# Decoder layer on one core: tokens and context handed in turned, the first norm's roots spread by TensorE, biases in one tile, and a new order of the loop

### What is the reference?

```python
x = x + attn(layernorm(x))             # h = x @ w_in.T + b_in; state = sigmoid(a)*state + b*h; y @ w_out.T + b_out
x = x + xattn(layernorm(x), ctx, mask) # softmax(x @ ctx.T * mask) * mask, renormalised, @ ctx; relu(. @ map_W.T + map_b)
x = x + ffn(layernorm(x))              # router keeps the top 96 of 128 tokens: gelu(x @ w_block); the others pass through
```

### What was edited?

kernel() lays out the inputs anew: tokens as (group, token, sequence, feature) and once more turned, context turned, the three weight matrices turned. In the loop:

- The context is loaded turned, and the mask is multiplied in by a tile of the mask's rows, loaded for each group from a scratch copy in DRAM by a broadcast. The context's turn on TensorE and its copy on ScalarE are gone.
- The first norm's roots are spread over a tile by TensorE (four transposes of broadcast columns), copied by ScalarE, and multiplied into the turned tokens by GpSimd. Centring is folded into w_in. The normed tile, its centring and its turn are gone.
- The biases b_in and b_out become one tile, which GpSimd adds to the tokens; the bf16 product that put b_out into PSUM is gone.
- The map's bias is added as VectorE scales the attended rows, now in four instructions; ScalarE applies relu, GpSimd adds the result to the tokens, where VectorE did both in one.
- The negated maximum is kept in PSUM rather than in SBUF.
- A group takes two iterations more; every engine has a new order; loads have three buffers in place of two; each load and store moves longer rows.

```diff
-    FIRST, LAST = 0, NG + 5
+    FIRST, LAST = 0, NG + 7
+        peak = s_ps[:, J * Q:J * Q + J]
...
+            def load_mask_rows(g):
+                if has(g):
+                    wait_slot(sp, masked_ready, g, UL)
+                    if g == 0:
+                        sp.wait_ge(mask_stored, 16)
+                    rows = masks[:, J * g:J * (g + 1)].rearrange("c b q -> c (b q)").unsqueeze(1)
+                    sp.dma_start(mask_all[:, g % UL], rows.broadcast_to([COPIES, P // COPIES, J * Q])
+                                 ).then_inc(mask_loaded[g % UL], 16)
...
             for g in range(2, NG):
-                load(g)
+                load_tokens(g + 1)
+                load_context(g)
+                load_mask_rows(g)
+                load_turned(g + 1)
...
+            def scale_turned(g):
+                nc.gpsimd.tensor_tensor(flat(xTs[:, g % U]), flat(xT_in[:, g % UL]), flat(root_all[:, g % UL]),
+                                        ALU.mult).then_inc(xTs_ready, 1)
+            def mask_context(g):
+                nc.gpsimd.tensor_tensor(flat(c_masked[:, g % U]), flat(cT_in[:, g % UL]), flat(mask_all[:, g % UL]),
+                                        ALU.mult).then_inc(masked_ready, 1)
+            def add_bias(g):
+                nc.gpsimd.tensor_tensor(xs[:, g], xs[:, g], bias[:].unsqueeze(1).broadcast_to([P, J, D]),
+                                        ALU.add).then_inc(biased, 1)
+            def sum_x2(g):
+                wait_group(pool, att_clipped, g)
+                nc.gpsimd.tensor_tensor(xs[:, g], att[:, g % U], xs[:, g], ALU.add).then_inc(x2_ready, 1)
...
             for kk in range(FIRST, LAST + 1):        # GpSimd
-                mask_context(kk - 1)
-                norm1(kk - 1)
-                add_map_b(kk - 4)
-                centre2(kk - 2)
-                centre1(kk)
+                centre2(kk - 4)
+                sum_x2(kk - 6)
+                mask_context(kk - 2)
+                add_bias(kk - 3)
+                scale_turned(kk - 2)
...
+            def copy_roots(g):
+                nc.scalar.activation(flat(root_all[:, g % UL]), flat(h_ps[:]), ACT.Copy).then_inc(root_ready, 1)
+            def clip_attended(g):
+                nc.scalar.activation(flat(att[:, g % U]), flat(att[:, g % U]), ACT.Relu).then_inc(att_clipped, 1)
...
             for kk in range(FIRST, LAST + 1):        # ScalarE
-                copy_x1(kk - 3)
-                copy_x2(kk - 6)
-                copy_context(kk - 2)
-                norm3(kk - 5)
-                exponentials(kk - 3)
-                copy_x(kk - 1)
-                copy_gate(kk - 6)
-                copy_mapped(kk - 2)
-                copy_probs(kk - 3)
-                guess(kk - 2)
+                copy_x2(kk - 8)
+                guess(kk - 4)
+                copy_mapped(kk - 3)
+                clip_attended(kk - 6)
+                copy_x1(kk - 4)
+                norm3(kk - 7)
+                copy_probs(kk - 5)
+                copy_gate(kk - 8)
+                copy_roots(kk - 2)
+                exponentials(kk - 4)
...
+                wait_slot(dve, x2_ready, g)
+                for j in range(J):
+                    last = nc.vector.scalar_tensor_tensor(att[:, g % U, j], wide_view[:, j, 0:D], inv[:, g % V, j:j + 1],
+                                                          mapb_all[:], ALU.mult, ALU.add)
...
             for kk in range(FIRST, LAST + 1):        # VectorE
-                stats1(kk)
-                scan(kk - 2)
-                newton(kk - 3)
-                invert(kk - 4)
-                scale_attended(kk - 4)
-                maximum(kk - 3)
-                sum_x1(kk - 2)
-                stats2(kk - 2)
-                sum_x2(kk - 4)
-                stats3(kk - 4)
+                invert(kk - 6)
+                scale_attended(kk - 6)
+                newton(kk - 4)
+                scan(kk - 3)
+                stats1(kk)
+                stats3(kk - 6)
+                maximum(kk - 4)
+                sum_x1(kk - 3)
+                stats2(kk - 3)
...
+            def turn_roots(g):
+                wait_slot(pe, y_ready, g, 1)
+                wait_root(pe, rstd_ready, g, LN1)
+                for j in range(J):
+                    last = nc.tensor.transpose(h_ps[:, j], stat(rstd, g, LN1)[:, j:j + 1].broadcast_to([P, P]), ident[:])
+                last.then_inc(roots_turned, 1)
...
-                nc.tensor.matmul(flat(o_ps[:]), ones_bf[:, 0:S], flat(bout_parts[:]), start=True, stop=False)
...
             for kk in range(FIRST, LAST + 1):        # TensorE
-                turn_x1(kk - 3)
-                attend(kk - 4, kk - 7)
-                turn_context(kk - 2)
-                scores(kk - 3)
-                output_product(kk - 2)
-                feed_forward(kk - 6, kk - 4)
-                turn_x(kk - 1)
-                map_context(kk - 2)
-                turn_x2(kk - 5)
-                turn_probs(kk - 3)
-                input_product(kk - 1)
+                input_product(kk - 3)
+                turn_x1(kk - 4)
+                feed_forward(kk - 8, kk - 6)
+                turn_probs(kk - 5)
+                scores(kk - 4)
+                turn_roots(kk - 2)
+                output_product(kk - 3)
+                turn_x2(kk - 7)
+                attend(kk - 5, kk - 8)
+                map_context(kk - 2)
```

More of the change, by code:

```diff
@@ L15 @@
 U = 2
-V = 4
+UL = 3
+COPIES = 4
+V = 8
+LEAD = 2
+TRAIL = 3
 EPS = 1e-5
@@ L20, with decoder_layer @@
 CAPACITY = 0.75
[L23 to L26, removed]
+def decoder_layer(nc: bass.Bass, x, xT, cT, mask, maskT_dram, w_inT_dram, b_in, a, b, w_outT_dram, b_out, map_WT, map_b, w_router,
+                  w_block, masks, out):
+    NG, S, _, D = x.shape
+    Q = cT.shape[3]
+    B = NG * J
     DROP = S - max(1, int(S * CAPACITY))
@@ L59, in decoder_layer @@
         decay_row = sb("decay_row", [P, J, S])
+        bias_scan = sb("bias_scan", [P, S])
+        bout_all = sb("bout_all", [P, P])
+        bias = sb("bias", [P, P])
         mapb_all = sb("mapb_all", [P, P])
@@ L126, in decoder_layer @@
         b_in_loaded = sem("b_in_loaded")
[L127 to L130, removed]
+        bout_loaded = sem("bout_loaded")
         mapb_loaded = sem("mapb_loaded")
         block_loaded = sem("block_loaded")
+        mask_columns_loaded = sem("mask_columns_loaded")
+        mask_nat_loaded = sem("mask_nat_loaded")
+        mask_cast = sem("mask_cast")
+        mask_stored = sem("mask_stored")
         setup_dve = sem("setup_dve")
-        filled = sem("filled")
-        w_in_scaled = sem("w_in_scaled")
-        mask_cast = sem("mask_cast")
-        bias_made = sem("bias_made")
[L138 to L149, removed]
+        ones_made = sem("ones_made")
+        exp_done = sem("exp_done")
+        decay_ready = sem("decay_ready")
+        decay_made = sem("decay_made")
+        w_in_centred = sem("w_in_centred")
+        w_in_copied = sem("w_in_copied")
+        w_out_scaled = sem("w_out_scaled")
+        bias_scanned = sem("bias_scanned")
+        bias_projected = sem("bias_projected")
+        bias_made = sem("bias_made")
+        columns_made = sem("columns_made")
+        x_loaded = [sem(f"x_loaded{s}") for s in range(UL)]
+        xT_loaded = [sem(f"xT_loaded{s}") for s in range(UL)]
+        cT_loaded = [sem(f"cT_loaded{s}") for s in range(UL)]
+        mask_loaded = [sem(f"mask_loaded{s}") for s in range(UL)]
+        root_ready = sem("root_ready")
         bn1_done = sem("bn1_done")
@@ L157, in decoder_layer @@
         shift_ready = sem("shift_ready")
[L158 to L161, removed]
+        roots_turned = sem("roots_turned")
+        xTs_ready = sem("xTs_ready")
+        biased = sem("biased")
         h_done = sem("h_done")
@@ L252, in _, with load_mask, store_mask, load_bias @@
         def _(sp):
[L253 to L260, removed]
+            def load_mask():
+                sp.dma_start(mask_int[:], mask).then_inc(mask_nat_loaded, 16)
+            def store_mask():
+                sp.wait_ge(mask_cast, 1)
+                sp.dma_start(masks.rearrange("c b q -> b c q"), mask_nat[:].unsqueeze(1).broadcast_to([B, COPIES, Q])).then_inc(mask_stored, 16)
+            def load_bias():
+                sp.dma_start(w_outT[:], w_outT_dram).then_inc(w_out_loaded, 16)
+                sp.dma_start(bout_all[:], b_out.rearrange("(o d) -> o d", o=1).broadcast_to([P, D])).then_inc(bout_loaded, 16)
+            def load_map():
+                sp.dma_start(mapWT[:], map_WT).then_inc(map_loaded, 16)
+                sp.dma_start(mask_turned_int[:], maskT_dram).then_inc(mask_columns_loaded, 16)
+            def load_rest():
                 sp.dma_start(mapb_all[:], map_b.rearrange("(o d) -> o d", o=1).broadcast_to([P, D])).then_inc(mapb_loaded, 16)
@@ L263, in load_later, with load_tokens @@
                 sp.dma_start(block_in[:, D:D + 1], w_router.rearrange("(d o) -> d o", o=1)).then_inc(block_loaded, 16)
-            def load(g):
```

(173 more changed lines are left out.)

269 lines of the change are left out of this document (96 added, 173 removed).

### What does the profiler show before the change?

How to read it: one execution, slowest core, us unless ns; L and a number is a source line. 1 busy time by engine, 2 the same in 40 slices (tenths; PEclk the granted TensorE clock), 3 DMA queues, 4 the chain that set the end, 5 groups by cost and what they waited for, 6 DMA issues and landing times.

```text
span 187.0 us, 3178 instructions
## 1 busy us (share of the span) xinstructions
PE 138.2 (74%) x1016; PEld 121.3 (65%) x1016; DVE 156.9 (84%) x353; ACT 125.1 (67%) x293; POOL 99.0 (53%) x98
## 2 busy tenths in 40 slices
PE   0038899798999999999999999999987664400000
PEld 0023878786989889898898988989886553400000
DVE  0489678999999999999999999989888782589990
ACT  2112147578798988989889898898998737593000
POOL 4453286586775868758687586775342092100000
PEclk9999999999999999999999999999999667555555
DMA  5900421503404033040330404100000000136737
GB/s 136 209 6 0 109 74 40 109 22 88 108 5 110 9 103 90 19 113 10 102 98 14 109 14 98 53 4 2 0 2 4 0 0 0 45 104 187 214 123 224
DMA packets 26085, 12.87 MB, mean 69 GB/s; under 512 B 1363, under 2 KB 26070, under 8 KB 26070
## 3 DMA queue, kind: packets, MB, share of 16 engines
q1 hardware_dynamic: 25494, 12.49, 25.1%
q10 hardware_dynamic: 576, 0.20, 0.6%
HBM read 8.49 MB, written 4.19 MB: 68 GB/s over the span
## 4 chain that ended last, share of the span: by engine, by line
PE 57%; DVE 25%; ACT 5%; issue 5%; DMA 2%; SPq 2%; DVEq 1%; POOL 1%
PE wide L834 7%; PE o_ps L801 7%; PE h_ps L789 7%; PE wide L850 6%; PE s_ps L820 6%; PE m_ps L811 6%; PE p_ps L748 4%; DVE gate L662 3%; PE h_ps L748 3%; PE s_ps L748 3%; DVE bn L579 3%; PE t_ps L748 3%; DVE yT L559 3%; PE m_ps L748 2%; DVE gate L670 2%
## 5 line engine op out<-in xcount | busy, mean ns | idle before, releaser
L579 DVE BATCH_NORM_STATS2 bn<-xs 128x6 f32<-128x256 f32 x96 | 35.5, 421 | 7.6 <-DMA xs<-in_x 6.4
L325 POOL TENSOR_TENSOR xn<-xs,bn 128x512 f32<-128x512 f32 x16 | 21.9, 1370 | 24.8 <-DVE bn L579 24.8
L427 ACT ACTIVATE probs<-s_ps,negmax,rstd 128x120 f32<-128x120 f32 x64 | 23.6, 450 | 11.3 <-DVE negmax L617 11.3
L453 ACT ACTIVATE xn<-xs,shift,rstd 128x128 f32<-128x128 f32 x64 | 26.2, 482 | 1.6 <-DVE shift L552 1.5
L344 POOL TENSOR_TENSOR att<-att,mapb_all 128x512 f32<-128x512 f32 x16 | 20.3, 1268 | 12.0 <-DVE att L573 12.0
L316 POOL TENSOR_TENSOR xn<-xn,rstd 128x512 f32<-128x512 f32 x16 | 16.7, 1042 | 12.9 <-DVE rstd L550 12.9
L850 PE MATMUL wide<-block_in,xn3T 128*128 128x129 f32 x128 | 19.1, 297 | 5.2 <-ACT xn3T L443 4.2
L559 DVE TENSOR_TENSOR_SCAN yT<-decay_row,h_ps 128x512 f32<-128x512 f32 x16 | 19.4, 1210 | 2.6 <-PE h_ps L789 2.6
L850 PEld LDWEIGHTS wide<-block_in,xn3T 128*128 128x128 f32 x128 | 17.2, 209 | 6.1 <-ACT gate L449 2.7
L834 PE MATMUL wide<-c_mapped,probsT 120*128 120x129 f32 x128 | 18.7, 291 | 0.8 <-ACT probsT L436 0.8
L801 PEld LDWEIGHTS o_ps<-w_outT,yT 128*128 128x128 f32 x128 | 17.6, 200 | 1.9 <-DVE yT L559 1.4
(11 more groups left out here) (93 smaller groups left out, 296.9 us busy)
## 6 DMA issues: line engine op xcount, KB each, us to landing
xs<-in_x SPq DMA_DIRECT2D x16, 256.0 KB, 3.5
out<-gate SPq DMA_DIRECT2D x8, 512.0 KB, 3.2
c_in<-in_ctx SPq DMA_DIRECT2D x16, 240.0 KB, 3.3
w_nat<-in_L_attn_w_in ACTq DMA_DIRECT2D x1, 64.0 KB, 2.6
w_nat<-in_L_attn_w_out ACTq DMA_DIRECT2D x1, 64.0 KB, 4.2
w_nat<-in_L_xattn_map_W ACTq DMA_DIRECT2D x1, 64.0 KB, 4.1
mapb_all<-in_L_xattn_map_b SPq DMA_DIRECT2D x1, 64.0 KB, 3.8
block_in<-in_L_ffn_w_block SPq DMA_DIRECT2D x1, 64.0 KB, 3.2
```

What stands on the lines that cost most here:

```text
L325: nc.gpsimd.tensor_tensor(xn2[:, g % U], xs[:, g], mean.unsqueeze(2).broadcast_to([P, J, D]), ALU.subtract).then_inc(xn2_ready, 1)
L427: last = nc.scalar.activation(probs[:, g % U, j], s_view[:, j], ACT.Exp, bias=negmax[:, g % V, j:j + 1], scale=stat(rstd, g, LN2)[:, j:j + 1])
L453: last = nc.scalar.activation(dst[:, j], xs[:, g, j], ACT.Identity, bias=stat(shift, g, which)[:, j:j + 1], scale=stat(rstd, g, which)[:, ...
L579: last = nc.vector.bn_stats(pair, xs[:, g, j:j + 2].rearrange("p j d -> p d j"))
```

### How fast was the old version?

| | before |
|---|---|
| median of 3 runs | 189.18 us (186.52 to 215.32) |
| the profiled execution: its time / its span | 188.8 us / 187.0 us |
| PE, DVE, ACT, POOL busy | 138.2, 156.9, 125.1, 99.0 us |

### Faster or slower?

| | before | after |
|---|---|---|
| median | 189.23 us (186.52 to 215.32, 4 runs) | 205.39 us (204.85 to 207.16, 4 runs) |
| the profiled execution: its time / its span | 188.8 / 187.0 us | 205.56 / 202.7 us |
| PE, DVE, ACT, POOL busy | 138.2, 156.9, 125.1, 99.0 us | 133.0, 138.5, 127.5, 103.1 us |

What follows compares the result with a forecast made beforehand. The prediction took TensorE to bound the kernel before, and a ring of about 7.25 us an iteration after. It summed 189.2 - 7 (loop) - 2 (start) + 1.5 (end) to about 181.5 us, between 175 and 190.

Steps and rivals of the forecast that it cites:

- What bounds the loop: Full loop: TensorE bounds it at 7.77 us an iteration; the change takes off 0.41 us (context's turn) and 0.22 us (bias product).
- the 7.14 us of the sum: Full loop: TensorE's time for one iteration after the change, 7.77 - 0.63 us.
- A ring of about 7.25 us through ScalarE and VectorE: Full loop: exponentials, copy, roots' guess, Newton, scan, statistics and maximum close a ring, setting about 7.25 us an iteration.
- the term of -7 us for the loop: Full loop: 0.5 us less an iteration, over 14 full iterations 7 us.
- The strongest way to a slower kernel: Loop ring through ScalarE and VectorE takes 8.1 us, two added iterations cost full length: some 198 us; slower given 0.15.
- The end, +1 to 2 us: Last scan to last product, 28 us: one iteration more before a group's feed-forward, more dependences than load, adds 1 to 2 us.
- The start, -2 us: Start of the kernel: the bf16 splitting of the bias leaves VectorE, saving some 2 us.
- The loads, under what the queues move: Loads double to nearly 1 MB an iteration, some 140 GB/s, under the 209 to 224 GB/s of the busiest slices.

### Why was the prediction wrong?

The forecast was 181.5 us, in a range of 175 to 190; the kernel took 205.39 us against 189.23 before. The main cause is one place in GpSimd's queue: the sum of the bias tile was written behind the mask product, which waits for the scores of the group two before. With that line alone moved ahead, the kernel took 188.91 us, 16.5 us less.

- **What bounds the loop** (TensorE, at 7.77 us an iteration, less 0.63 us for the context's turn and the bias product). This was right as a bound, though the kernel as changed did not reach it: with the bias sum moved, TensorE works without a gap and an iteration takes 7.05 us, even below the 7.14 us of the sum.
- **A ring of about 7.25 us through ScalarE and VectorE.** Here the prediction failed. It looked for a ring, and chose the one through the exponentials, the roots and the statistics, which is no bound: with the bias sum moved it fits into 7.05 us. The ring that closed goes from the scores through GpSimd's mask product and bias sum, VectorE's sum and statistics, GpSimd's centring and TensorE's turn back to the scores, and takes 8.31 us. The prediction gives no reason for leaving GpSimd's queue out of the loop's term; its busy time, 53% of the span before, does not show such a ring, for a ring asks for the latency of each operation and for its place in the queue, not for the share of busy time. So the term of -7 us for the loop became +7.2 us from the first scan to the last, and with the line moved it is -9.5 us. Two ways of cutting the ring agree on it: with a third buffer for the masked context an iteration takes 7.25 us and the kernel 195.14, with the bias sum ahead of the mask product 7.05 and 188.91.
- **The strongest way to a slower kernel**, 198 us, had the rough size of the iteration (8.1 us) and a lengthened drain, but named the ring through ScalarE and VectorE. That its 8.1 us lies close to the measured 8.31 is luck.
- **The end, +1 to 2 us.** Mis-sized: from the last scan to the last feed-forward it takes 35.3 us in place of 28.1, 7.2 more. The step that failed is that a chain of dependences costs its bare length. In this drain, where no new group comes in, each engine still keeps the order written for the full loop, and the last group stands behind rankings, Newton steps, guesses and norms of groups ahead of it. With the bias sum first and the last four iterations in another order, the stretch shrank from 34.9 to 30.4 us and the kernel from 188.91 to 182.65 us. Another reordering, which put a copy of the gate ahead of the third norm, shortened the stretch by only 0.9 us.
- **The start, -2 us.** Measured +1.1 us. The splitting of the bias was gone, but the mask's trip through DRAM (3.0, 4.25 and 5.65 us, one after the other) came into its place on the path, because GpSimd and TensorE were to work on the mask first. With the bias sum first and the first group's tokens put ahead of its mask in the loads and in both queues, the first scan came 5.7 us earlier, but the kernel gained only some 2 us (186.28 us), since later steps still need the mask.
- **The loads, under what the queues move.** Right: the full loop waits for none, at a measured 117 GB/s between 60 and 120 us.

So the gain that was forecast for the loop is real, and two things hid it: a ring that one line makes, and a longer route at the end that gives back 7 us. Of the 2.3 us by which the best drain measured is still longer than the 28.1 us of before, 1.9 lie between the last exponentials and their product (3.4 us against 1.5), behind another group's feed-forward and the copy of its gate; whether an order exists that takes them back was not tried.

### What carries over to other kernels?

When an instruction is added to an in-order queue, look at what the instruction just ahead of it waits for: a short operation with no need of its own takes over that wait and hands it to everything behind it, and a buffer count of two is enough to close it into a ring. Count each candidate ring through every engine, the idle ones too, by the durations and queue places of its members. Price a deeper pipeline by its drain: an order that is good in the full loop makes the last group wait behind the others, here for 7 us, and some of that comes back with an order of its own for the last iterations.

### What did the runs show of the hardware?

GpSimd's sum or product of two tiles of 512 fp32 elements took 1.27 us, and the same form with one value per partition and sequence in place of the second tile 1.04 us (the products by the mask column and by the root, before). The second centring has that form too. It took 1.05 us after the change, but 1.42 us (median) before, where it started while VectorE was summing two SBUF tiles, as at 99.40 us beside a sum from 99.23 to 99.91. Its first two, ahead of the first such sum, took 1.05 and 1.04 us there. The change turned two of the cheap form into the dear one, 1.21 us for the 480 elements of the mask and 1.27 us for the roots.

In these traces small operations of VectorE took as long as a GpSimd operation. The product that gives the negated maximum (128x4 elements) took 775 ns on average while the maximum lay in SBUF, and 162 ns with it in PSUM. Newton steps, else 0.17 us, took 1.2 us while GpSimd was summing; with the bias sum moved ahead, in the drain, VectorE and then GpSimd (start, us):

```profile
146.62 1.18 DVE L579 SCALAR_TENSOR_TENSOR refining<-bn,refining 128x4 f32<-128x4 f32 x1
147.84 1.19 DVE L581 SCALAR_TENSOR_TENSOR rstd<-refining,guessed 128x4 f32<-128x4 f32 x1
149.06 0.16 DVE L583 SCALAR_TENSOR_TENSOR shift<-bn,rstd 128x4 f32<-128x4 f32 x1
```

```profile
146.53 2.48 POOL L396 TENSOR_TENSOR xn<-xs,xn 128x512 f32<-128x512 f32 x2
```

The GpSimd row holds two operations, of 1.24 us each on average; the slow steps run beside them, and once GpSimd stops at 149.01 the next step is short again. The Trainium skill, "SBUF — State Buffer", section "Who interferes with whom", calls the port pair that VectorE and GpSimd share an exclusive lock, and says that a VectorE instruction with two SBUF inputs contends with a GpSimd instruction that reads SBUF; these rows agree with it.
